# A fixed-point selective scan on one Trainium2 core: the damped update of y moved from VectorE to TensorE and ScalarE

### What is the reference?

```python
def fp_step(y_prev):
    x_tilde = (x - y_prev) @ W_mix.T + y_prev
    bc = _shift1(y_prev) @ W_bc.T
    Bt = bc_normalize(B0 + bc[..., :D_STATE])
    Ct = bc_normalize(C0 + bc[..., D_STATE:])
    y = _selective_scan(x_tilde, delta, A, Bt, Ct, D)
    return layer_norm(y)                    # gamma * n + beta
y0 = zeros_like(x)
y_star = fori_loop(0, 8, lambda i, y: y + STEP * (fp_step(y) - y), y0)   # STEP = 0.99
y = fp_step(y_star)
z2 = z + _shift1(y) @ W_zy.T
return silu(z2) * y @ W_out.T
```

### What does the change do?

Before, ScalarE wrote gy = 0.01 y + 0.99 beta at the start of a slot, and VectorE computed y = 0.99 gamma n + gy from the transposed normalised n in PSUM. After it, TensorE adds a kept tile wT to n in PSUM (two products with the identity), and ScalarE writes y = 0.99 gamma (n + wT) + bk, where bk holds beta times a factor of the iteration. ScalarE then stores 0.01 times the same PSUM bank into wT for the next iteration. GpSimd clears wT at the start of each chunk. The product of y with W_bc goes to the second bank of yps, and the sums of y of both halves share the first bank, which ScalarE copies out in one instruction. ScalarE's squares of bcs come ahead of the last eighth of U, and five of VectorE's steps stand two or three tiles later. TensorE's mix_x comes after mix_bc.

```diff
-D_STATS, D_AGGR, D_NORM, D_UPDATE, D_COPY, D_SUM, D_INVERSE, D_INPUTS, D_DX = \
-    (7, 8, 9, 13, 16, 18, 20, 20, 23)
+D_STATS, D_AGGR, D_NORM, D_COPY, D_SUM, D_INVERSE, D_INPUTS, D_DX = (7, 8, 9, 18, 20, 23, 23, 25)
@@ ScalarE
-            def slot(u, b, i, nth=None, last=False, nxt=True, midway=None, ahead=None):
+            def slot(u, b, i, last=False, midway=None, ahead=None):
                 w, o = u - 1, 1 - b
                 head(o, i)
-                if not last:
-                    old_y(o, nth)
-                for blk in range(2):
-                    act.wait_ge(summed, w * 8 + 7 + blk)
-                    A(yTs[:, blk, :], yps[:, blk, 0:T], ACT.Copy).then_inc(y_ev, 1)
-                    if blk == 0:
-                        for h in range(A_END, A_COPY):
-                            v_times_b(u, b, h)
+                for h in range(A_END, A_COPY):
+                    v_times_b(u, b, h)
+                y_out_T(w)
...
                 if last:
                     y_final(w, o)
+                else:
+                    y_step(w, o, i)
                 for h in range(A_NORM, 8):
                     if h == 7 and midway:
                         midway()
+                    if h == 7 and not last:
+                        c_square(u + 1)
                     v_times_b(u, b, h)
-                if nxt:
-                    form(u + 1, o)
                 if not last:
-                    act.wait_ge(y_new, nth + 1)
+                    form(u + 1, o, lambda: keep_w(o), squared=True)
+                    act.wait_ge(gy_ok, w * 2 + 2)
                     alone(act)
                     tail(o, i)
+            def y_out_T(w):
+                act.wait_ge(summed, w * 8 + 8)
+                A(yTs[:, :, :].rearrange("p k t -> p (k t)"), yps[:, 0, :], ACT.Copy).then_inc(y_ev, 1)
-            def old_y(b, nth):
-                act.wait_ge(y_new, nth)
-                for blk in range(2):
-                    A(gy[:, blk, :], yT[:, b, blk, 1:T + 1], ACT.Identity, bias=damp[:, blk, 1:2],
-                      scale=1.0 - STEP).then_inc(gy_ok, 1)
+            def y_step(w, b, i):
+                act.wait_ge(n_T, w + 1)
+                alone(act)
+                for blk in range(2):
+                    A(yT[:, b, blk, 1:T + 1], mm[:, 1, blk * T:(blk + 1) * T], ACT.Identity,
+                      bias=bk[:, bass.ds(i, 1), blk:blk + 1].rearrange("p o k -> p (o k)"),
+                      scale=damp[:, blk:blk + 1]).then_inc(gy_ok, 1)
+            def keep_w(b):
+                A(wT[:, b, :, :].rearrange("p k t -> p (k t)"), mm[:, 1, :], ACT.Copy, scale=1.0 - STEP)
@@ VectorE
-                                mm[:, 1, 0:NT * 2 * NS].rearrange("p (t m) -> p t m", t=NT),
+                                yps[:, 1, 0:NT * 2 * NS].rearrange("p (t m) -> p t m", t=NT),
-            def update(w, b):
-                dve.wait_ge(n_T, w + 1)
-                dve.wait_ge(gy_ok, w * 2 + 2)
-                for blk in range(2):
-                    last = V.scalar_tensor_tensor(yT[:, b, blk, 1:T + 1], mm[:, 1, blk * T:(blk + 1) * T],
-                                                  damp[:, blk, 0:1], gy[:, blk, :], ALU.mult, ALU.add)
-                last.then_inc(y_new, 1)
+            for k in range(EV - 1):
+                V.tensor_scalar(bk[:, k, :], chan[:, :, 1], 1.0 - (1.0 - STEP) ** (k + 1), None, ALU.mult)
@@ TensorE
             def reduce(u, g):
-                    last = MM(yps[32 * j:32 * j + 32, g % 2, 0:T], sel[:, :], gring[:, g % 4, j, :],
+                    last = MM(yps[32 * j:32 * j + 32, 0, g % 2 * T:(g % 2 + 1) * T], sel[:, :], gring[:, g % 4, j, :],
-            def forth_n(w):
+            def forth_n(w, kept=None):
                 pe.wait_ge(l_n, w * 2 + 2)
...
-                        last = TR(mm[:, 1, blk * T + 128 * tt:blk * T + 128 * tt + 128],
-                                  nrm[:, tt, 128 * blk:128 * blk + 128], ident[:, :])
+                        last = MM(mm[:, 1, blk * T + 128 * tt:blk * T + 128 * tt + 128],
+                                  nrm[:, tt, 128 * blk:128 * blk + 128], ident[:, :], start=(blk == 0 and tt == 0),
+                                  stop=(kept is None), is_transpose=True, skip_group_check=True)
+                if kept is not None:
+                    for blk in range(2):
+                        last = MM(mm[:, 1, blk * T:(blk + 1) * T], ident[:, :], wT[:, kept, blk, :], start=False, stop=True,
+                                  skip_group_check=True)
                 last.then_inc(n_T, 1)
...
-                        def forth():
-                            forth_n(w)
-                            mix_x(b)
                         def again():
                             pe.wait_ge(gy_ok, w * 2 + 2)
-                            pe.wait_ge(y_new, nth + 1)
                             pe.wait_ge(y_head, w + 1)
                             mix_bc(w + 2, b)
+                            mix_x(b)
@@ GpSimd, start of a chunk
                 pool.wait_ge(bn_ok, c * UC + 1)
+                alone(pool)
+                nc.gpsimd.memset(wT[:, :, :, :], 0.0)
```

More of the change, by code:

```diff
@@ L98, in adaln_block_kernel @@
         chan = sb("chan", [128, 2, 2])
-        damp = sb("damp", [128, 2, 2])
+        damp = sb("damp", [128, 2])
         Dbc = sb("Dbc", [128, DI])
@@ L107, in adaln_block_kernel @@
         bs1s = sb("bs1s", [128, 2 * HS // 128])
-        nx = sb("nx", [128, NTT, DM])
+        wT = sb("wT", [128, NB, 2, T])
+        bk = sb("bk", [128, EV - 1, 2])
         hT = sb("hT", [128, TOK])
@@ L148, in adaln_block_kernel @@
         nrm = sb("nrm", [128, NT, DI])
-        gy = sb("gy", [128, 2, T])
         xmid = sb("xmid", [128, NC, NTT, DM])
@@ L175, in adaln_block_kernel @@
         l_stat = sem("l_stat"); l_agg = sem("l_agg"); l_sd = sem("l_sd"); l_neg = sem("l_neg"); l_nmr = sem("l_nmr"); l_rs = sem("l_rs")
-        l_n = sem("l_n"); n_T = sem("n_T"); gy_ok = sem("gy_ok"); y_head = sem("y_head"); y_new = sem("y_new")
+        l_n = sem("l_n"); n_T = sem("n_T"); gy_ok = sem("gy_ok"); y_head = sem("y_head")
         y_tail = sem("y_tail")
@@ L200, in states_before @@
             return 2 * c + 4 * max(c - 1, 0)
+        nx = wT[:, 1, :, :].rearrange("p k (j d) -> p (k j) d", d=DM)
         def alone(eng):
@@ L261, in adaln_block_kernel @@
         gel = xT[:, :, :]
-        xTs = gy[:, :, :].rearrange("p k t -> p (k t)")[:, 0:3 * 128].rearrange("p (s t) -> p s t", s=3)
+        xTs = wT[:, 0, :, :].rearrange("p k t -> p (k t)")[:, 0:3 * 128].rearrange("p (s t) -> p s t", s=3)
         actw = xm[:, :, :].rearrange("p k w -> p (k w)")[:, 0:3 * HR].rearrange("p (s k t) -> p s k t", s=3, k=3)
@@ L267, in adaln_block_kernel @@
         spare = [cexp[:, :, :, :].rearrange("p t n d -> p (t n d)"), flat[:, o3 + NCST:NTILE * NB * T],
-                 uflat[:, 6144 + NASG * NTL:8192], nx[:, :, :].rearrange("p k d -> p (k d)")]
+                 uflat[:, 6144 + NASG * NTL:8192], wT[:, 1, :, :].rearrange("p k t -> p (k t)")]
         late = [yT[:, :, :, :].rearrange("p b k t -> p (b k t)"), hTn[:, :], hT[:, :]]
@@ L513, in c_spread, with c_tiles @@
                       ACT.Copy, scale=rn[:, tt, 1:2]).then_inc(cexp_ok, 1)
-            def c_tiles(vu, b, between=None):
-                c_square(vu)
+            def c_tiles(vu, b, between=None, squared=False):
+                if not squared:
+                    c_square(vu)
                 c_norm(vu)
@@ L527, in c_out, with form @@
                       ACT.Copy).then_inc(crep_ok, 1)
-            def form(vu, b, between=None):
-                c_tiles(vu, b, between)
+            def form(vu, b, between=None, squared=False):
+                c_tiles(vu, b, between, squared)
                 for h in range(A_C):
@@ L697, in chunk @@
                     u = c * UC + i * 2
-                    n = c * (UC - 2) + i * 2 + 1
-                    slot(u + 1, 1, i, n)
-                    slot(u + 2, 0, i, n + 1)
+                    slot(u + 1, 1, i)
+                    slot(u + 2, 0, i)
                 w = c * UC + UC - 2
@@ L703, in chunk @@
                     norm_in(c + 1)
-                slot(w + 1, 1, EV - 1, last=True, nxt=False, midway=(lambda: x_out_T(c + 1)) if more else None,
+                slot(w + 1, 1, EV - 1, last=True, midway=(lambda: x_out_T(c + 1)) if more else None,
                      ahead=(lambda: delta_in(c + 1, (w + 1) * 16 + 8)) if more else None)
@@ L711, in chunk @@
                     squares(c + 1, 1)
-                act.wait_ge(summed, (w + 1) * 8 + 7)
-                A(yTs[:, 0, :], yps[:, 0, 0:T], ACT.Copy).then_inc(y_ev, 1)
                 if more:
                     xm_out(c + 1, 0)
-                act.wait_ge(summed, (w + 1) * 8 + 8)
-                A(yTs[:, 1, :], yps[:, 1, 0:T], ACT.Copy).then_inc(y_ev, 1)
+                y_out_T(w + 1)
                 if more:
@@ L844, in _ @@
             dve.sem_inc(x_mid, 1)
-            dve.sem_inc(y_new, 1)
```

(39 more changed lines are left out.)

### What does the profiler show before the change?

The page is one execution under the profiler, slowest core; times in us unless marked ns, Lnnn a source line. Parts: engine busy times, 40 slices in busy tenths (PEclk is TensorE's granted clock), DMA queues, the critical chain, the costliest instruction groups (busy, mean ns, idle before and its releaser), DMA issues.

```text
span 2010.0 us, 46957 instructions
## 1 busy us (share of the span) xinstructions
PE 1719.2 (86%) x14448; PEld 1259.3 (63%) x14448; DVE 1841.2 (92%) x3060; ACT 1581.0 (79%) x4185; POOL 1581.1 (79%) x1294
## 2 busy tenths in 40 slices
PE   5888888888898999887988999887989998887984
PEld 3556656655666666665666666665666666655884
DVE  4899999997999999988899999998999999996565
ACT  5888888878888888868788888868888888853453
POOL 1898999985788888875788888875888888873674
PEclk8999999989999999989899999989999999998998
DMA  2000000000000000000000000000000000023013
GB/s 54 1 1 0 0 0 0 0 0 1 1 0 0 0 0 0 0 1 1 1 0 0 0 0 0 0 1 1 2 0 0 0 0 0 0 75 110 27 51 95
DMA packets 25810, 21.25 MB, mean 11 GB/s; under 512 B 6166, under 2 KB 22316, under 8 KB 25740
## 3 DMA queue, kind: packets, MB, share of 16 engines
q1 hardware_dynamic: 22988, 14.74, 2.5%
q0 software_dynamic: 2752, 5.64, 1.0%
HBM read 15.46 MB, written 4.92 MB: 10 GB/s over the span
## 4 chain that ended last, share of the span: by engine, by line
PE 34%; DVE 14%; ACT 11%; POOL 9%; issue 8%; DVEq 1%; DMA 1%; POOLq 0%; ACTq 0%; SPq 0%
PE ups L1448 13%; DVE hring L955 7%; POOL gring L399 6%; PE yps L1425 6%; PE mm L1388 4%; ACT U L487 3%; ACT nrm L563 2%; ACT decay L545 2%; PE mm L1380 2%; DVE hring L965 2%; POOL y_rows L448 1%; PE ups L1454 1%; POOL U L441 1%; DVE xD L849 1%; PE mm L1405 1%
## 5 line engine op out<-in xcount | busy, mean ns | idle before, releaser
L399 POOL TENSOR_TENSOR gring<-hring,crep 128x1024 f32<-128x1024 f32 x576 | 1363.7, 2367 | 235.8 <-DVE hring L965 149.2
L487 ACT ACTIVATE U<-v,Bn 128x256 f32<-128x256 f32 x2176 | 896.6, 499 | 0.0
L955 DVE TENSOR_TENSOR_SCAN hring<-decay,hcar,ups 128x512 f32<-128x512 f32 x663 | 794.0, 1261 | 15.5 <-PE ups L1448 15.5
L1448 PE MATMUL ups<-ident,U 128*128 128x128 f32 x4608 | 733.0, 285 | 17.9 <-ACT U L487 6.3
L1448 PEld LDWEIGHTS ups<-ident,U 128*128 128x128 f32 x4608 | 555.3, 151 | 229.4 <-issue 152.4
L965 DVE TENSOR_TENSOR_SCAN hring<-decay,hcar,ups 128x256 f32<-128x256 f32 x978 | 663.8, 729 | 32.8 <-PE ups L1448 16.6
L1425 PE MATMUL yps<-gring,sel 128*32 128x256 f32 x4608 | 373.6, 397 | 116.9 <-POOL gring L399 114.5
L1425 PEld LDWEIGHTS yps<-gring,sel 128*32 128x32 f32 x4608 | 91.6, 109 | 220.0 <-POOL gring L399 175.9
L1388 PE MATMUL mm<-imix,yT 128*128 128x256 f32 x544 | 129.0, 380 | 0.0
L1454 PEld LDWEIGHTS ups<-ident,hcaT 72*128 72x128 f32 x816 | 125.9, 195 | 0.0
L1454 PE MATMUL ups<-ident,hcaT 72*128 (+1 forms) x816 | 116.2, 212 | 0.0
(11 more groups left out here) (252 smaller groups left out, 2117.9 us busy)
## 6 DMA issues: line engine op xcount, KB each, us to landing
decay<-in_We SPq DMA_DIRECT2D x12, 384.0 KB, 6.8
decay<-in_We SPq DMA_DIRECT2D x12, 192.0 KB, 6.6
gring<-y_rows SPq DMA_DIRECT2D x8, 256.0 KB, 4.6
xmid<-in_hidden SPq DMA_DIRECT2D x8, 128.0 KB, 3.1
h_rows<-U SPq DMA_DIRECT2D x4, 256.0 KB, 3.5
out<-xmid SPq DMA_DIRECT2D x8, 128.0 KB, 1.9
U<-h_rows,nx POOLq DMA_INDIRECT x43, 2.8
y_rows<-U,nx POOLq DMA_INDIRECT x43, 2.3
```

The source lines that it names most:

```text
L399: nc.gpsimd.tensor_tensor(gring[:, g % 4, :, :], hring[:, g % 4, :, :], crep[:, b, q:q + 1, :].to_broadcast([128, 4, T]), ALU.mult).then_i ...
L487: last = A(U[:, q, tt, :, 32 * n:32 * n + 32], v[:, b, tt, :].rearrange("p (k d) -> p k d", k=8), ACT.Copy, scale=Bn[:, b, tt, 4 * q + n:4 ...
L955: V.tensor_tensor_scan(hring[:, g % 4, 2 * k:2 * k + 2, :].rearrange("p j t -> p (j t)"), decay[:, tile // 2, b, :, :].rearrange("p j t -> ...
L1448: last = MM(ups[:, bank, at:at + 128], U[:, q, tt, 4 * blk + j, :], ident[:, :], start=True, stop=not state, is_transpose=True, skip_group ...
```

### What were the times without the change?

| | |
|---|---|
| time, median of 3 runs | 2007.07 us (2006.34 to 2007.79) |
| profiled execution: time / span | 2011.77 / 2010.0 us |
| mean granted TensorE clock | 0.969 |
| VectorE busy | 1841.2 us, 92% |
| TensorE busy | 1719.2 us, 86% |
| ScalarE busy | 1581.0 us, 79% |
| GpSimd busy | 1581.1 us, 79% |
| ScalarE, PSUM to SBUF: 128x256 copy (yTs) / 128x512 copy (crep) / 128x256 with scale and bias (nrm), 200 to 400 us | 375 / 575 / 548 ns |
| the chain that ended last | PE 34%, DVE 14%, ACT 11%, POOL 9%, issue 8% |

### Faster or slower?

The edit cost 5.9% of the run time.

The kernel with the change takes 2124.8 us (median; 2124.2 to 2125.7), against 2006.9 us for the kernel before in the same comparison: ratio 1.0587, 95% interval 1.0571 to 1.0604. It is 118 us slower. The forecast was 1966 us.

The account below looks back on a forecast made before the run. The prediction took VectorE, busy 100.00 of 100 us, to bound the loop of slots. It summed 2007 - 49 (update of y off VectorE) + 8 (path to the next slot) = 1966 us, range 1948 to 1994 us.

Parts of the forecast that it names:

- VectorE sets the pace, since it is busy for 100 of 100 us, so what it sheds is won: Loop of slots: VectorE, busy 100.00 of 100 us, bounds the slot; taking off y's update saves 0.76 us a slot.
- the 49 us of the sum: Gain claimed from taking y's update off VectorE: 0.76 us a slot over 64 slots of the loop.
- TensorE goes from 18.8 to 19.6 us of a slot of 21.25 us and stays below the pace: TensorE in a slot: two added products of 0.38 us each should leave it below VectorE's pace, with less slack.
- 0.76 us forecast from the mean of 380 ns: TensorE's two added products, forecast at 0.38 us each, taking its work from 18.8 to 19.6 us a slot.
- VectorE's later steps only change place: VectorE inside a slot: nothing is added, its later steps only move; no cost was put on them.
- The path to the next slot gives some back, 8 us in all, as the first quarter of U comes close to the time when VectorE needs it: Turn to the next slot: inverse norms about 0.5 us later; allowance of 0.1 to 0.15 us a slot.
- The strongest way to the other side is that ScalarE's chain becomes the pace, 2018 us: Rival: ScalarE's y, squares, norms, first quarter of U set the pace, about 2018 us; slower by over 0.2% had 0.08.
- the 0.9 us named: Added ScalarE waits a slot that must be exceeded for ScalarE's chain to become the pace.
- the copy of the sums: ScalarE's 128x512 copy (0.58 us), replacing one of two yTs copies; counted only as ScalarE work, filling its wait for rn.

### Why was the prediction wrong?

**The main cause of the 118 us: TensorE works through its program in order, and the change gave it one group of products more a slot than it has room for between the transposes that VectorE scans.** The room is behind the transposes of the normalised n, where TensorE has to wait for ScalarE's U anyway: about 1 us. Before, it was filled by mix_x, two products (1.03 us) that add x's part of the mixed input. The change put the two products with the kept tile there (again 1.03 us) and mix_x behind the product of y with W_bc, where nothing covers it. Along the kernels that were run, the loss splits like this:

- with the update on ScalarE, but no added products, mix_x right behind the transposes of n and VectorE's steps at their places of before: 2022.8 us, 15 us over before
- the two products with the kept tile added to that: 2054.2 us, 31 us more
- mix_x moved from behind these products to behind the product of y with W_bc: 2097.7 us, 43 us more
- VectorE's steps two to three tiles later: 2124.8 us, 27 us more

So 74 of the 118 us come from TensorE's added products and its order, and 27 from the steps. How the 74 us divide depends on the order in which the edits are made: with mix_x moved first it costs 59 us and the products 15. Products of the same size added to the kernel before cost 45 us, but there VectorE's own update waited for them (0.75 us a slot in chunk 0), a path that the kernel after does not have.

**"VectorE sets the pace, since it is busy for 100 of 100 us, so what it sheds is won": this step failed, and the 49 us of the sum with it.** The busy share was read rightly. But a chain across the engines was as long as VectorE's work beside it: the last sum of a slot, its copy, its turn, the statistics of the layer norm on VectorE, the normalisation and the sixth eighth of U on ScalarE, and only then TensorE's transposes for the ninth of the slot's 16 pairs of scans. The update stood ahead of the eighth. With the update gone, no products added and all orders as before, VectorE waited 0.57 us in chunk 0 one pair of scans behind the old place of the update, and in the other chunks 0.26 us there and 0.32 us ahead of bcs, the next small step; the kernel took 2022.8 us, not less than 2007.

The lead could have been read from the kernel before (starts on TensorE and VectorE, in chunk 2):

```profile
1179.97 0.98 PE L1380 MATMUL mm<-wbc,yT 128*128 128x32 f32 x8
...
1181.01 0.20 DVE L856 TENSOR_TENSOR bcs<-mm,xm 128x64 f32<-128x64 f32 x1
```

bcs began 1.04 us behind the products it needs; where it had to wait for them (in the kernel that took 2022.8 us) it began 1.02 us behind them. So its lead was about 0.02 us. By the same comparison the ninth pair in chunk 0 had a lead of some 0.12 us: its transposes began at 308.26 and its scan at about 309.26, 1.00 us later, against 0.88 us where it waits. These are estimates from the traces: of the 0.76 us taken from VectorE at most 0.02 to 0.12 us a slot could be won.

The Trainium skill says in Perfetto Trace Analysis, "Identifying the Most-Contended Engine", that the most-contended engine is the one with the highest occupancy and is to be optimized first. Here the engine with 100% occupancy was relieved and nothing was won, so in this case the measurement goes against that rule; what the runs show is that an engine can be full while a chain as long as its slot stands beside it.

**"TensorE goes from 18.8 to 19.6 us of a slot of 21.25 us and stays below the pace": wrong as a way of asking.** The share did stay low (84.13 of 100 us), and the kernel still lost by it. A share says nothing of where in the slot the work stands. In the order of the kernel with the change, TensorE has about 1 us to give just behind the transposes of n: with the products left out it waited 1.01 us there for ScalarE's U. Between the next groups of transposes it has none: mix_x, moved there, helped to make 3.56 us of the 2.40 us from one group to the next. The prediction named the added products and passed over the reordering, though it stood in the diff. The two products were also under-sized: 0.76 us forecast from the mean of 380 ns, 1.03 us measured, since each is two instructions in the profile (x4 in one slot).

**"VectorE's later steps only change place": wrong.** With the kernel otherwise as after, putting them back gave 27 us. Ahead of a scan that waits for TensorE, a step fills the wait; behind that scan, it adds to the slot. With the steps moved, VectorE waited 1.00 and 0.69 us in a slot of chunk 0, and did the reciprocal and v afterwards; with them back it waited 0.70 and 0.18 us.

**"The path to the next slot gives some back, 8 us in all, as the first quarter of U comes close to the time when VectorE needs it": seen, and under-sized.** The inverse norms came later, and the first scan of the next slot waited: 0.13 us in chunk 0 and about 0.3 us in the others, none in the kernel before. The transposes for it had waited 0.35 us for ScalarE's U. Over 16 and 48 slots that is some 17 us of waits, an estimate from these rows. With VectorE's steps back at their places this wait was gone, so it is part of those 27 us; what it cost by itself was not isolated.

**"The strongest way to the other side is that ScalarE's chain becomes the pace, 2018 us": not what cost most.** ScalarE's waits in chunk 0 grew (1.11 us for rn where it was 0.81, and a new one of 0.91 us for bcs), together by more than the 0.9 us named. But with only TensorE's order and VectorE's places put back, and all of ScalarE's new work kept, 70 of the 118 us went, and the wait for bcs fell to 0.2 us.

**No term stood for the copy of the sums.** It is what comes nearest to the 15 us that stay with everything else in order. TensorE began its first turn of the sums 1.44 us after it had begun the last sum, against 1.15 us before, for one 128x512 copy of 0.60 us now follows the last sum where half had been copied ahead. VectorE's statistics of the layer norm, which had followed its scans without a gap, then waited 0.12 us for that turn. The difference of 0.29 us is about the 0.25 us by which that kernel's slot is longer than before. This was read from the traces and not isolated in a run. The Trainium skill says in Perfetto Trace Analysis, "Optimizing Scalar/DVE Operations", that breaking up instructions may let work complete sooner where ScalarE is not saturated but causes bubbles on other engines. This trace agrees: with two copies joined into one, the next step came 0.29 us later.

### What carries over to other kernels?

Before work is taken from an engine that is full, ask what else has to be ready there: go through the instructions behind it, up to the next few, and see how long the inputs of each had been ready. The smallest of these leads, and not the busy time removed, bounds the gain; here it was the second scan behind the update, or the small step behind that. Work added to an in-order engine is priced at its place, by the wait that it fills or by the next producer that it pushes back, so a reordering in a diff is a term of the sum like an added instruction. Small steps on a starved engine belong ahead of the instruction that waits, not behind it.

### What did the runs show of the hardware?

In these traces a float32 product with a moving operand of 128x256 stands as two instructions: two products of the identity with the kept tile are x4 and took 1.03 us, one beginning about every 0.26 us, although the mean duration of one instruction of this form is shown as 380 ns, since they overlap. Priced by the mean and by the products in the source, the pair seemed to be 0.76 us. The transposes of 128x128 stand as one instruction each.
